# Sparse cross-attention: one load of the masks, another order of exponentials and queries, small loads moved to the stage before

### What does this kernel compute?

```python
Q = (x_text @ Wq).reshape(Bb, Tt, H, DH)            # 8 batches, 64 tokens, 4 heads of 32
K = (x_vision @ Wk).reshape(Bb, Gg, H, DH)          # 1601 context rows
scores = jnp.einsum('bthd,bghd->bhtg', Q, K) / np.sqrt(DH).astype(np.float32)
scores = jnp.where(vision_mask[:, None, None, :], scores, -jnp.inf)
topv, topi = jax.lax.top_k(scores, K_TOP)           # 32
probs = jax.nn.softmax(topv, axis=-1)
attn = jnp.zeros_like(scores).at[bi, hi, ti, topi].set(probs)
attn_mean = attn.mean(axis=1)
V = x_vision @ Wv
c_t = jnp.einsum('btg,bgd->btd', attn_mean, V)
c_t = c_t * text_mask[..., None]
x = layernorm(x_text, g_norm_in, b_norm_in)
scale_in, shift_in = jnp.split(c_t @ W_film_in + b_film_in, 2, axis=-1)
...
```

### What does the change do?

The masks of all eight batches are loaded by one pair of transfers into 8 partitions of each half and turned into 0 and -1e30 once; the product picks a batch's row with a matrix `one_batch` that holds ones in that row alone. `mask` loses its second buffer. ScalarE's `put_mix` of a batch moves behind the first exponentials of the next one, and the reciprocal of the totals moves one round later in `pick`. The first layer's transposes move ahead of the first keys, and the product of queries goes between key chunks 1 and 2. In the last batch the second half's exponentials are cut in two parts (1024 and 577 columns), VectorE subtracts them in place of GpSimd and makes the shares in place of ScalarE, and the averaging starts after the first part. The text mask, `w_v` and the small vectors of `film_and_mlp` are allocated in a class `Early` and loaded at the end of the load list of `xattn1_context`.

```diff
-def xattn1_context(g, c_T):
+def xattn1_context(g, early):
...
-        mask8 = s.sb("mask8", [P, 2, CTX], U8)
-        mask = s.sb("mask", [P, 2, CTX], BF16)
+        mask8 = s.sb("mask8", [P, CTX], U8)
+        mask = s.sb("mask", [P, CTX], BF16)
...
-            load_mask(0)
+            for r in range(2):
+                sp.dma_start(mask8[r * SEQ:r * SEQ + NB, :], d["mask_ctx1"]).then_inc(mask_in, 16)
             load_turned(1)
-            load_mask(1)
             load_context(0)
...
             for b in range(2, NB):
-                load_mask(b)
                 load_context(b)
                 if b + 2 < NB:
                     load_turned(b + 2)
+            early.load(sp, d)
...
-            prepare(0)
-            prepare(1)
+            pool.tensor_scalar(one_batch[:], stack[:, 0:NB].unsqueeze(2).to_broadcast([P, NB, P]), 1.0, 0.0, ALU.mult,
+                               ALU.add).then_inc(one_batch_ready, 1)
+            pool.wait_ge(mask_in, 32)
+            pool.tensor_scalar(mask[:], mask8[:], -MASKED, MASKED, ALU.mult, ALU.add).then_inc(mask_ready, 1)
             for b in range(NB):
-                for r in range(2):
+                for r in range(1 if b == NB - 1 else 2):
                     pool.wait_ge(exped, 2 * b + r + 1)
                     sc = scores[:, b % KEEP, r, :]
                     pool.tensor_tensor(sc, sc, left[:, r, :], ALU.subtract).then_inc(probs_ready, 1)
-                    if r == 0 and b + 2 < NB:
-                        prepare(b + 2)
...
-                    if n == 0:
+                    if n == 1:
                         aside()
...
+            for j, part in enumerate((slice(0, FIRST_COLS), slice(FIRST_COLS, CTX))):
+                dve.wait_ge(last_exped, 3 + 2 * j)
+                dve.tensor_tensor(sc[:, part], sc[:, part], left[:, 1, part], ALU.subtract).then_inc(last_probs, 1)
...
             for b in range(NB):
                 exponentials(b, 0)
+                if b >= 1:
+                    put_mix(b - 1)
                 if b + 2 < NB:
                     put_keys(b + 2)
                 exponentials(b, 1)
                 if b + 2 < NB:
                     put_scores(b + 2)
-                put_shares(b)
+                if b < NB - 1:
+                    put_shares(b)
                 put_mean(b)
-                put_mix(b)
+            put_mix(NB - 1)
...
             def score(b):
-                pe.wait_ge(mask_ready, b + 1)
...
-                        last = pe.matmul(bank_of_scores(b, c, r)[:, 0:hi - lo], ones[half, :], mask[half, b % 2, lo:hi],
+                        last = pe.matmul(bank_of_scores(b, c, r)[:, 0:hi - lo], one_batch[half, b, :], mask[half, lo:hi],
                                          start=False, stop=True)
...
-            pe.wait_ge(wk_in, 16)
-            keys(0)
-            pe.wait_ge(norm.normed, NT)
             for t in range(NT):
+                pe.wait_ge(norm.normed, t + 1)
...
+            pe.wait_ge(wk_in, 16)
+            keys(0, (0, 1))
             pe.wait_ge(h_out, NT)
             pe.wait_ge(wq_in, 16)
-            pe.wait_ge(keys_out, NC)
             for k in range(KD):
-                last = pe.matmul(ks[0][:], wq[:, k, :], g.hT[:, k, :], start=(k == 0), stop=(k == KD - 1))
+                last = pe.matmul(mean[0][:].rearrange("p b q -> p (b q)"), wq[:, k, :], g.hT[:, k, :], start=(k == 0),
+                                 stop=(k == KD - 1))
             last.then_inc(q_full, 1)
+            keys(0, (2, 3))
             pe.wait_ge(q_out, HEADS)
...
+class Early:
+    def __init__(self, s):
+        self.c_T = s.sb("c_T", [P, KC, TOK])
+        self.w_v = s.sb("w_v", [P, KC, D])
+        self.mask8 = s.sb("mask8", [P, TOK], U8)
...
+    def load(self, sp, d):
+        sp.dma_start(self.w_v[:], d["L1_xattn_Wv"]).then_inc(self.w_v_in, 16)
+        sp.dma_start(self.mask8[:], rows(d["mask_text"])).then_inc(self.v_in, 16)
+        for n, t in self.vecs.items():
+            src = rows(d[f"L1_xattn_{n}"]) if n == "mod_gate" else d[f"L1_xattn_{n}"]
+            sp.dma_start(t[:], src).then_inc(self.v_in, 16)
```

More of the change, by code:

```diff
@@ L2419, in xattn1_context @@
     KEEP = 3
+    FIRST_TILES = 8
+    FIRST_COLS = FIRST_TILES * P
+    c_T = early.c_T
     def size(t):
@@ L2428, in xattn1_context @@
         q_diag = s.sb("q_diag", [P, NB, P])
-        ones = s.sb("ones", [P, P], BF16)
+        one_batch = s.sb("one_batch", [P, NB, P], BF16)
         stack = s.sb("stack", [P, SEQ])
@@ L2452, in xattn1_context @@
         context_T_in = [[s.sem(f"context_T_in{i}_{c}") for c in range(NC)] for i in range(2)]
-        mask_in = [s.sem(f"mask_in{i}") for i in range(2)]
+        mask_in = s.sem("mask_in")
         pool_own, dve_own, act_own = s.sem("pool_own"), s.sem("dve_own"), s.sem("act_own")
         mask8_ready, mask_ready, stack_ready = s.sem("mask8_ready"), s.sem("mask_ready"), s.sem("stack_ready")
+        one_batch_ready, last_exped = s.sem("one_batch_ready"), s.sem("last_exped")
+        last_share, last_probs = s.sem("last_share"), s.sem("last_probs")
         h_full, h_out, q_full, q_out = s.sem("h_full"), s.sem("h_out"), s.sem("q_full"), s.sem("q_out")
@@ L2482, in load_turned @@
                     sp.dma_start(context_T[:, par, :, lo:hi], d["ctx_T"][b][:, :, lo:hi]).then_inc(context_T_in[par][c], 16)
-            def load_mask(b):
-                if b >= 2:
-                    sp.wait_ge(mask_ready, b - 1)
-                for r in range(2):
-                    sp.dma_start(mask8[r * SEQ:r * SEQ + 1, b % 2, :], d["mask_ctx1"][b:b + 1, :]
-                                 ).then_inc(mask_in[b % 2], 16)
             def load_context(b):
@@ L2521, in _ @@
             pool.memset(mask8[:], 1).then_inc(mask8_ready, 1)
-            pool.memset(ones[:], 1.0).then_inc(pool_own, 1)
             pool.tensor_tensor(stack[:], g.ident[:, 0:SEQ], g.ident[:, SEQ:P], ALU.add).then_inc(stack_ready, 1)
+            pool.memset(q_diag[:], 0.0).then_inc(pool_own, 1)
             pool.wait_ge(stack_ready, 1)
             pool.tensor_scalar(quarter[:], stack[:], 1.0 / HEADS, 0.0, ALU.mult, ALU.add).then_inc(stack_ready, 1)
[L2526 to L2534, removed]
-            prepare(0)
-            prepare(1)
+            pool.tensor_scalar(one_batch[:], stack[:, 0:NB].unsqueeze(2).to_broadcast([P, NB, P]), 1.0, 0.0, ALU.mult,
+                               ALU.add).then_inc(one_batch_ready, 1)
+            pool.wait_ge(mask_in, 32)
+            pool.tensor_scalar(mask[:], mask8[:], -MASKED, MASKED, ALU.mult, ALU.add).then_inc(mask_ready, 1)
             for b in range(NB):
-                for r in range(2):
+                for r in range(1 if b == NB - 1 else 2):
                     pool.wait_ge(exped, 2 * b + r + 1)
@@ L2579, in _ @@
                 pick(b, 1)
-            invert(NB - 1)
+            b = NB - 1
+            sc = scores[:, b % KEEP, 1, :]
+            dve.wait_ge(exped, 2 * b + 1)
+            dve.wait_ge(last_exped, 1)
+            dve.reciprocal(total[:, b % 2, :], total[:, b % 2, :]).then_inc(inverted, 1)
+            dve.wait_ge(inverted, b + 1)
+            dve.wait_ge(mean_full, 2 * b)
+            for r in range(2):
+                dve.tensor_scalar(share[:, r, :], quarter[:], total[:, b % 2, r:r + 1], None, ALU.mult
+                                  ).then_inc(last_share, 1)
+            for j, part in enumerate((slice(0, FIRST_COLS), slice(FIRST_COLS, CTX))):
+                dve.wait_ge(last_exped, 3 + 2 * j)
+                dve.tensor_tensor(sc[:, part], sc[:, part], left[:, 1, part], ALU.subtract).then_inc(last_probs, 1)
         @block.scalar
@@ L2584, in _, with put_keys @@
             own = Steps(act, act_own)
-            def put_keys(b):
-                for c, (lo, hi) in enumerate(CHUNKS):
+            def put_keys(b, chunks=range(NC)):
+                for c in chunks:
+                    lo, hi = CHUNKS[c]
                     act.wait_ge(keys_full, NC * b + c + 1)
@@ L2609, in exponentials @@
                 own.wait()
+                if b == NB - 1 and r == 1:
+                    act.activation(best_exp[:], best[:, b % 2, r, :], ACT.Exp, bias=top, scale=SCALE,
+                                   accum_out=total[:, b % 2, r:r + 1]).then_inc(last_exped, 1)
+                    for part in (slice(0, FIRST_COLS), slice(FIRST_COLS, CTX)):
+                        for t in (left[:, r, part], scores[:, b % KEEP, r, part]):
+                            act.activation(t, t, ACT.Exp, bias=top, scale=SCALE).then_inc(last_exped, 1)
+                    return
                 own.did(act.activation(best_exp[:], best[:, b % 2, r, :], ACT.Exp, bias=top, scale=SCALE,
@@ L2643, in _ @@
             norm.on_scalar(act, g.eps[:])
-            put_keys(0)
             for t in range(NT):
@@ L2648, in _ @@
                                ACT.Copy).then_inc(h_out, 1)
-            act.wait_ge(pool_own, 2)
+            put_keys(0, (0, 1))
+            act.wait_ge(pool_own, 1)
```

(66 more changed lines are left out.)

### What does the profiler show before the change?

The page is one execution under the profiler, slowest core; times in us unless marked ns, Lnnn a source line. Parts: engine busy times, 40 slices in busy tenths (PEclk is TensorE's granted clock), DMA queues, the critical chain, the costliest instruction groups (busy, mean ns, idle before and its releaser), DMA issues. The chain is left out here.

```text
span 2596.5 us, 26998 instructions
## 1 busy us (share of the span) xinstructions
PE 2236.0 (86%) x10194; PEld 1341.1 (52%) x10194; DVE 1044.8 (40%) x2135; ACT 735.0 (28%) x1462; POOL 421.4 (16%) x477
## 2 busy tenths in 40 slices
PE   5799999999999885799999878776898966599996
PEld 2355555555555433444444435444454434499996
DVE  4345655655655025200000258777294035422110
ACT  2334544544444112211111143342153101111111
POOL 0000000000000000489993111222000000000001
PEclk8999999999999997799999988776899987799998
DMA  5001222122121220868877364231400010556552
GB/s 193 26 15 47 72 74 64 52 75 75 41 70 54 93 73 21 315 261 315 314 309 282 131 212 134 95 114 39 171 33 16 0 66 2 218 210 242 218 207 92
DMA packets 131539, 327.33 MB, mean 126 GB/s; under 512 B 39857, under 2 KB 89170, under 8 KB 111827
## 3 DMA queue, kind: packets, MB, share of 16 engines
q1 hardware_dynamic: 99392, 297.20, 31.7%
q10 hardware_dynamic: 29202, 19.49, 2.4%
q0 software_dynamic: 2816, 8.92, 1.0%
HBM read 303.22 MB, written 21.24 MB: 125 GB/s over the span
## 5 line engine op out<-in xcount | busy, mean ns | idle before, releaser
L868 PE MATMUL a_mix<-a_xn,a_probs_T 128*128 128x384 f32 (+1 forms) x832 | 313.4, 493 | 14.3 <-issue 10.2
L797 PE MATMUL a_sc<-a_wk_centred,a_ctx_T 128*128 128x512 f32 x624 | 288.3, 599 | 4.3 <-DVE a_keys L462 2.3
L1774 PE MATMUL c_gate_up<-c_w_wide,c_h_rows 128*128 128x512 f32 x480 | 210.9, 592 | 0.0
L868 PEld LDWEIGHTS a_mix<-a_xn,a_probs_T 128*128 128x128 f32 (+1 forms) x832 | 145.5, 191 | 119.8 <-issue 72.3
L797 PEld LDWEIGHTS a_sc<-a_wk_centred,a_ctx_T 128*128 128x128 f32 x624 | 117.9, 192 | 129.2 <-issue 106.0
L1679 DVE TENSOR_TENSOR c_hidden<-c_silu,c_gate_up 128x512 f32<-128x512 f32 x38 | 26.1, 688 | 355.1 <-PE c_gate_up L1774 343.3
L2198 PE MATMUL f_ring<-f_picked_T,f_w 128*128 128x160 f32 x1024 | 146.6, 304 | 1.0 <-DVE f_picked_T L2039 1.0
L1774 PEld LDWEIGHTS c_gate_up<-c_w_wide,c_h_rows 128*128 128x128 f32 x480 | 90.1, 190 | 108.1 <-issue 108.1
L462 DVE SCALAR_TENSOR_TENSOR a_keys<-a_k_bias,a_std,a_sc 128x512 f32<-128x512 f32 (+1 forms) x104 | 77.1, 742 | 167.6 <-PE a_sc L797 167.6
L2198 PEld LDWEIGHTS f_ring<-f_picked_T,f_w 128*128 128x128 f32 x1024 | 142.9, 193 | 1.3 <-DVE f_picked_T L2039 1.1
L2213 PE MATMUL f_ring<-f_hidden,f_w 128*128 128x160 f32 x1024 | 141.2, 300 | 0.4 <-ACT f_hidden L2100 0.4
(11 more groups left out here) (489 smaller groups left out, 3505.6 us busy)
## 6 DMA issues: line engine op xcount, KB each, us to landing
c_w_wide<-in_L_ffn_W SPq DMA_DIRECT2D x68, 1024.0 KB, 7.0
f_w<-in_L_ffn_W SPq DMA_DIRECT2D x32, 2048.0 KB, 9.5
c_w_down<-in_L_ffn_W SPq DMA_DIRECT2D x34, 1024.0 KB, 7.5
a_ctx_T<-in_ctx_T SPq DMA_DIRECT2D x48, 384.0 KB, 3.6
a_xn<-in_ctx SPq DMA_DIRECT2D x24, 768.0 KB, 6.4
d_context_T<-in_ctx_T SPq DMA_DIRECT2D x24, 768.0 KB, 10.5
d_context<-in_ctx SPq DMA_DIRECT2D x8, 2304.0 KB
mixed_context<-a_mixed_T ACTq DMA_DIRECT2D x84, 64.0 KB, 1.8
```

The source lines that it names most:

```text
L797: last = pe.matmul(key_bank(b, t), ctx_T[:, n % AHEAD, k, cols], wk_centred[:, k, :], start=(k == 0), stop=(k == KC - 1))
L868: ins = pe.matmul(mix[:, 0:DC], probs_T[0:m, t, p * P:(p + 1) * P], xn[0:m, b % 2, t, :], start=(t == 0), stop=(t == CT - 1))
L1774: last = pe.matmul(gate_up[2 * (u % 2) + part][:], h[:, k, :], w_wide[:, i % WIDE_RING, k, :], start=(k == 0), stop=(k == KD - 1))
```

### How fast was the old version?

| | |
|---|---|
| median of 3 runs | 2594.85 us |
| profiled execution: its own time | 2598.24 us |
| profiled execution: span of the trace | 2596.5 us |
| mean granted TensorE clock, of full speed | 0.923 |
| PE busy | 2236.0 us (86%) |
| DVE busy | 1044.8 us (40%) |
| ACT busy | 735.0 us (28%) |
| POOL busy | 421.4 us (16%) |

### What was predicted before the run?

The loop was taken as bound by VectorE's 30 us a batch or, where TensorE runs low, its own round. Gains of 32 + 3 + 2.5 + 5.5 = 43 us, taken down to 40 for the clock, gave 2555 us, between 2542 and 2576.

### Did it help?

The kernel now needs 1.0% less time.

The changed kernel took 2569.05 us (median of 4 runs, 2565.35 to 2577.89), against 2597.73 us for the kernel before in the same comparison: 28.7 us less, a ratio of 0.9899 with a 95% interval of 0.987 to 0.9928. That is faster, inside the predicted range, by 28.7 us where about 40 were forecast.

A forecast was written before the change was run, and what follows sets the result against it.

The forecast's parts named there:

- the loop's term: In the loop over batches: with the mask made once and exponentials earlier, about 32 us less in all.
- The mask's wait is on the path: In the loop, TensorE's score product waits six times for the mask, 36.7 us in total; this wait goes.
- The exponentials ahead of the mix's copy: On ScalarE, a batch's first-half exponentials no longer stand behind the previous mix's copy; no size of its own.
- 31 to 33 us a batch: Loop time per batch after the change, from 36.6 us, with VectorE's 30 us or TensorE's round left.
- The ends: Gains outside the loop: head about 3 us, cut last half about 2.5 us, next stage's start 5 to 6 us.
- The head: At the stage's start, queries between the first keys hide the four diagonal copies: about 3 us.
- The small loads: At the boundary to the next stage, loads issued early let that stage start 5 to 6 us sooner.
- The cut last half: At the end of the loop, the last half cut in two starts its averaging about 2.5 us sooner.
- Slower if the clock fell in the keys too: TensorE at 1.2 GHz in the keys doubles their 8.6 us: 43 us a batch, about 2615 us; slower: 0.02.

### Why was the prediction right in direction and range, and the loop's term was mis-sized?

The kernel became faster by 28.7 us because four gains add up in the two traces. The loop over the batches became 15.5 us shorter: VectorE, which picks the 32 best keys batch by batch and works from the loop's start to its end, waited 30.3 us in it where it had waited 46.2. The last half of the last batch, cut in two, gave 2.7 us; the head of the stage 5.6 us, with the queries' product between the first keys; and the start of the next stage 7.0 us, with its small loads already there. A slower last mix took 1.0 us back: 29.8 us in all, with one trace of each kernel. With head and loads undone, and the loop as changed, the kernel took 2578.3 us; with the masks and the place of the mix's copy undone, and head and loads as changed, 2587.55 us; the kernel before took 2596.6 us beside both. That leaves 18.3 and 9.1 us of gain, together 27.4. The forecast had 43 us in its sum and said 40; of the loop's 32 us in it, 15.5 came.

*The mask's wait is on the path.* Right, but it paid less than a quarter of its length. TensorE waited 36.7 us for the mask before and none after, and the forecast put the loop's gain at about 32 us, near that whole wait. With the masks made for each batch again, and all else as changed, the wait was back at 36.8 us, but VectorE's picks took only 9.0 us longer, and the kernel 2581.4 us.

*The exponentials ahead of the mix's copy.* Named, but given no time of its own. With the mix copied first again, and all else as changed, the kernel took 2576.9 us, VectorE's picks 9.1 us longer, and the stretch from the first shares to the last averaging 10.6 us longer, 8.1 us of them in the last two batches. VectorE then waited 39.5 us in all, for the subtraction, in place of 30.3, so it has fewer of its picks done when TensorE has no more keys and scores to make. With mask and order undone together the picks took 286.5 us, as before the change; the later reciprocal, still in place, gained nothing there.

*31 to 33 us a batch.* This is the step that failed. Take the five steady batches, from the shares of batch 0 to those of batch 5, in which keys and scores are still being made. After the change they took 34.7 to 37.5 us, 36.9 on average, against 38.5 before. The forecast had said itself that a batch without a mask wait took about 35 us: from the shares of batch 4 to those of batch 5 the kernel before took 35.3 us, with 1.3 us of waiting for the mask. It had also seen that the round of TensorE and ScalarE could end the batch in place of VectorE, and that an averaging at 1.2 GHz takes 10.9 us. It went down to 31 to 33 us all the same, and took the low clock for an exception worth 3 us in all. It was the rule: all eight averagings of the changed kernel took 10.9 us at a clock of 0.50, while in the kernel before two of the first five took 5.8. Over those five, averaging went from 42.6 to 54.7 us and the mix from 30.4 to 33.7 us, together 15.4 us. So of the 32.4 us of mask waits in this stretch 15.4 were given back to the clock, and another 12.6 to TensorE's wait for ScalarE's score copies: five times 2.9 us in place of 1.9 us in all. The score products themselves took 3.7 us less. That leaves 8.1 us, and 8.2 were measured.

The main cause of the missing 11 us is thus the round through TensorE and ScalarE, 37.5 us long where the forecast had at most 33. It contains the averaging and mix at the low clock and, on ScalarE, the second exponentials between key copies and score copies. Two runs show it. With idle products added to the changed kernel where TensorE waits, the granted clock stayed at 1.00 over the steady batches, the averaging took 5.8 us, a batch 29.9 us on average, and the kernel 2543.1 us. With the second exponentials moved ahead of the key copies, and no other edit, the averaging stayed at 8.9 to 10.2 us, a batch took 31.4 us on average, and the kernel 2544.2 us. Either one brings about 25 us, because VectorE's 30.1 us a batch is the next limit; so neither the clock nor the order alone is the reason, but the round that both lengthen.

The Trainium skill, in "TensorE: Matmul & The Clock Gate", section "HAM oscillation — how this bites in real kernels", tells of a loop whose short bursts of products stand between longer waits for loads, and which falls back to the half clock in every turn. The trace agrees in the turn by turn fall: 1.00 in the product of keys and 0.50 in the averaging in the changed kernel, 1.00 in both once the waits were filled. Here, though, the waits are for ScalarE and much shorter than the products between them: 2.9 and 1.5 us in a round of 37.5 us.

*The ends.* The head was forecast at 3 us, for the queries' four copies that were to be hidden, and gave 5.6. From TensorE's first product to the first scores it took 4.0 us less, mostly because TensorE's waits of 2.6 us for these copies and 0.9 us for the transposes' copies are gone. The other 1.6 us come from the first product starting that much sooner behind the norm's statistics; in the kernel before it had waited for the load of the first context rows. The small loads were forecast at 5 to 6 us and gave 7.0: the product of values began 3.1 us after the last copy, not 10.0. The cut last half was forecast at 2.5 us: from the end of the last pick to the last averaging were 7.0 us before and 4.3 after, so 2.7 us. It is read from the traces and was not run alone; head and loads were undone only together.

*Slower if the clock fell in the keys too.* It did not: in batches 1 to 7 the product of keys took 8.56 to 8.58 us at 1.00. The forecast's sum for this case does not come out: 43 us in place of 36.6 over six batches, less 11 us at the ends, is about 27 us more and gives 2622 us, not 2615.

### What carries over to other kernels?

A wait that is taken off a loop is worth at most the distance to the next limit, and the next limit is the longest round through the engines, not the busiest engine: add up the round in order, with the durations it will have after the change. TensorE's products can be slower after the change than before it, so look at the granted clock of each stretch, and ask what the sum is with them at the low level. Where one engine works from a loop's start to its end, as VectorE does here, the waits inside its work are the time that the loop can still give: 46.2 us before, 30.3 after the change. When two engines pass work to and fro, the order of the third one's list decides which of its work hides beside a long product; here a swap of two calls, made on the changed kernel, was worth another 25 us, nearly as much as the whole change.

### What did the runs show of the hardware that was not expected?

The same averaging of 52 products took 5.81 us or about 10 to 10.95 us in one kernel behind the same long wait: with a mask wait of 7.7 to 7.8 us and the scores behind it, batches 1 and 3 of the kernel before ran at 1.00 and batches 2 and 4 near 0.5, and with the masks undone alone the pattern came back in the same batches. The short wait right ahead, for the shares, did differ: 1.2 to 1.3 us in the fast ones, 1.7 in the slow ones. Which of the two brings about the other is not shown.

Within an averaging, work without a gap did not bring the clock back. In batch 2 of the kernel before the clock was 0.95 in the 3 us up to its start, 0.62 in its first 3 us and 0.50 after that, with TensorE busy all the time; in the changed kernel it stayed at 0.50 through all 10.9 us of an averaging in which TensorE was never idle.

A TensorE that does more can end sooner: with 20 and 10 extra products a batch, 2.9 and 1.5 us of them, in the places where TensorE had waited for ScalarE, the averaging and mix behind them became 7.5 us shorter (5.81 + 4.73 against 10.94 + 7.1 us).
